# Sixteen-head attentions with half-row score products and interleaved passes, and a feed-forward in one program

### What does this kernel compute?

```python
def _L1_ffn_ref(x, w1_w, w1_s, w2_w, w2_s, h1_w, h1_s, h2_w, h2_s, w3_w, w3_s):   # 128 -> 512 -> 512 -> 512 -> 128
    h = jax.nn.silu(_tlin(x, w1_w, w1_s)) * _tlin(x, w2_w, w2_s)
    h = jax.nn.gelu(_tlin(h, h1_w, h1_s), approximate=False)
    h = jax.nn.gelu(_tlin(h, h2_w, h2_s), approximate=False)
    return _tlin(h, w3_w, w3_s)
...
# _L1_attn_a_ref: causal softmax attention, 16 heads, a slope of the position per head (ALiBi), then Wo
# _L3_attn_b_ref: softmax attention over the block of 128 tokens itself and the one on either side, |i - j| <= 128, with biases
...
x = x + _L1_attn_a_ref(_layernorm(x, axis=-1), L1_attn_a_Wq, ...)
x = x + _L1_ffn_ref(_layernorm(x, axis=-1), L1_ffn_w1_w, ...)
x = x + _L1_attn_b_ref(_layernorm(x, axis=-1), L1_attn_b_w_qk, ...)
x = x + _L1_ffn_ref(_layernorm(x, axis=-1), L1_ffn_w1_w, ...)
...
x = x + _L3_attn_b_ref(_layernorm(x, axis=-1), L3_attn_b_Wq, ...)
```

### What does the change do?

In the attentions six of the nine products stay, so a head needs 48 rows (54 with slopes, 57 with the maximum), and of four heads two lie in rows 0 to 63 and two in rows 64 to 127 (`LANES`). A score of the first pass and one of the second, always of different halves, are asked next to each other; the masks of both follow them. Slopes come by a transfer and no longer from GpSimd. The feed-forward is one unrolled program for its four blocks, in which the last product of a block stands behind the first ones of the next.

```diff
@@ l1_ffn
-        with nc.Fori(0, NTOK - BLK + 1, BLK) as tb:
-            with stage(nc, "g_ready", "g_done", "a_done", "h1_ready", "h1_done", "h2_ready", "h2_done", "y_ready", "added") as (...):
...
+        UP_BANK = (5, 6, 7, 4)
...
+                def gates(b):
                     for c in range(C):
...
+                        if b:
+                            pe.wait_ge(h1_done, C * (b - 1) + c + 1)
+                        nc.tensor.matmul(PS[:, c, :], W["L1_ffn_w1"][:, blk(c, P)], k.XN[:, blk(b)], start=True, stop=True).then_inc(s_ready, 1)
+
+                def ups(b):
                     for c in range(C):
...
+                        if b:
+                            pe.wait_ge(h2_done, C * (b - 1) + C)
+                        if b and c == C - 1:
+                            pe.wait_ge(added, b)
+                        nc.tensor.matmul(PS[:, UP_BANK[c], :], W["L1_ffn_w2"][:, blk(c, P)], k.XN[:, blk(b)], start=True, stop=True).then_inc(up_ready, 1)
...
+                for b in range(NBLK):
+                    gates(b)
+                    if b:
+                        third(b - 1)
+                    ups(b)
+                    first(b)
+                    second(b)
+                third(NBLK - 1)
...
@@ head_attention
+    masks_first = lambda x: [j for j in range(first[x][1] // P, first[x][2] // P) if (j == first[x][0] if causal else j != first[x][0])]
     SLOTS = 3
     SCALE = 8.0 ** -0.5
-    MROW = 102 if causal else 72
-    RAW, FULL = (102, 105) if causal else (72, 75)
+    LANES, SPLIT = 2, ((0, 0), (0, 1), (0, 2), (1, 0), (1, 1), (2, 0))
+    SLOPES = 6 if causal else 0
+    PLACE = 8 * len(SPLIT)
+    RAW = PLACE + SLOPES
+    FULL = RAW + 3
+    LOADS = LANES * (9 + (2 if causal else 0))
+    lane_rows = lambda lane, n: slice(64 * lane, 64 * lane + n)
+    head_first = lambda t: 2 * (t % 2) + t // 2
+    head_second = lambda t: 2 * (1 - t % 2) + t // 2
     with ExitStack() as st:
         def sb(n, shape, dt=F32):
             return k.sbuf(st, n, shape, dt)
         parts = nc.dram_tensor(pre + "parts", (2, 16, 3, 8, NTOK), BF16).ap()
         lows = nc.dram_tensor(pre + "lows", (2, 3, HG, BLK), BF16).ap()
-        QX, KX = sb("at_qx", [P, 3, HG, SEQ], BF16), sb("at_kx", [P, 3, HG, SEQ], BF16)
...
-                rows = slice(24 * n, 24 * n + 24)
-                sp.dma_start(QX[rows, u % 3, :, :], parts[0, heads, :, :, tokens].rearrange("g c d t -> (c d) g t")).then_inc(LOADED[u % 3], 16)
-                if causal and n == 0 and u < 3:
-                    sp.dma_start(KX[72:96, u, :, :], parts[1, heads, :, :, tokens].rearrange("g c d t -> (c d) g t")).then_inc(LOADED[u], 16)
-                for c in range(3):
-                    rows = slice(24 * n + 8 * c, 24 * n + 8 * c + 8)
-                    sp.dma_start(KX[rows, u % 3, :, :], parts[1, heads, n, :, tokens].rearrange("g d t -> d g t")).then_inc(LOADED[u % 3], 16)
+            tokens = blk(u // 4, SEQ)
+            for lane in range(LANES):
+                heads = slice(HG * (u % 4) + 2 * lane, HG * (u % 4) + 2 * lane + 2)
+                top = 64 * lane
+                for p, (c, _) in enumerate(SPLIT):
+                    sp.dma_start(QX[top + 8 * p:top + 8 * p + 8, u % 3, :, :], parts[0, heads, c, :, tokens].rearrange("g d t -> d g t")).then_inc(LOADED[u % 3], 16)
+                for at, n in ((0, 3), (24, 2), (40, 1)):
+                    sp.dma_start(KX[top + at:top + at + 8 * n, u % 3, :, :], parts[1, heads, 0:n, :, tokens].rearrange("g c d t -> (c d) g t")).then_inc(LOADED[u % 3], 16)
+                if causal:
+                    for g in range(2):
+                        slopes = SLT[0:SLOPES, heads.start + g, :].unsqueeze(1).to_broadcast([SLOPES, 4, SEQ // 4])
+                        sp.dma_start(QX[top + PLACE:top + RAW, u % 3, g, :].rearrange("p (r t) -> p r t", r=4), slopes).then_inc(LOADED[u % 3], 16)
 
         with ExitStack() as early:
             def sb(n, shape, dt=F32):
...
-                    own(pool.memset(QX[64:96, :, :, :], 0.0))
                 else:
-                    own(pool.memset(KX[64:96, :, :, :], 1.0))
+                    own(pool.memset(KX[32:64, :, :, :], 1.0))
+                    own(pool.memset(KX[96:P, :, :, :], 1.0))
             layernorm(k, k.X, k.XN, beside=layer_constants)
 
             with stage(nc, "proj", "v_proj", "high_done", "rest_done", "mid_done", "low_done", "v_out", "own_d", "rows_known", "rows_started", "rows_made", "slopes_cut", "first_rows") as (
...
                                 sp.wait_ge(rows_made, 1)
-                                for slot in range(3):
-                                    sp.dma_start(KX[96:105, slot, :, :], KROWS[96:105, :].unsqueeze(1).to_broadcast([9, HG, SEQ])).then_inc(PLACED, 16)
+                                for lane in range(LANES):
+                                    at = 64 * lane + PLACE
+                                    sp.dma_start(KX[at:at + 9, :, :, :].rearrange("p s g t -> p (s g) t"), KROWS[0:9, :].unsqueeze(1).to_broadcast([9, 6, SEQ])).then_inc(PLACED, 16)
+                                sp.wait_ge(first_rows, 1)
                             load(sp, 0)
 
 
...
                     i, c, e = first[x]
-                    if x == 0 and g == 0:
-                        pe.wait_ge(LOADED[u % 3], 16 * 12 * (u // 3 + 1) + (16 if causal else 0))
+                    lane, g = divmod(head_first(t), 2)
+                    if x == 0 and t == 0:
+                        pe.wait_ge(LOADED[u % 3], 16 * LOADS * (u // 3 + 1))
                         if causal:
-                            pe.wait_ge(PLACED, 48)
-                            if u:
-                                pe.wait_ge(rows_ready, u)
+                            pe.wait_ge(PLACED, 32)
                     if n >= 3:
                         pe.wait_ge(s_maxed, n - 2)
-                    mm = nc.tensor.matmul(PS[:, n % 3, 0:e - c], QX[0:RAW, u % 3, g, blk(i, P)], KX[0:RAW, u % 3, g, c:e], start=True, stop=True)
-                    for j in range(c // P, e // P):
-                        if j == i if causal else j != i:
-                            mm = nc.tensor.matmul(PS[:, n % 3, j * P - c:(j + 1) * P - c], k.identb[:, :], ABOVE[:, 0 if j >= i else 1, :], start=False, stop=True, skip_group_check=True)
-                    mm.then_inc(s_ready, 1)
-
-                def score_turned(u, x, g):
-                    n = N2 * u + HG * x + g
+                    rows = lane_rows(lane, RAW)
+                    mm = nc.tensor.matmul(PS[:, n % 3, 0:e - c], QX[rows, u % 3, g, blk(i, P)], KX[rows, u % 3, g, c:e], start=True, stop=True)
+                    if not masks_first(x):
+                        mm.then_inc(s_ready, 1)
+
+                def score_masks(u, x, t):
+                    n = N1 * u + HG * x + t
+                    i, c, e = first[x]
+                    for j in masks_first(x):
+                        mm = nc.tensor.matmul(PS[:, n % 3, j * P - c:(j + 1) * P - c], k.identb[:, :], ABOVE[:, 0 if j >= i else 1, :], start=False, stop=True, skip_group_check=True)
+                    if masks_first(x):
+                        mm.then_inc(s_ready, 1)
+
+                def score_turned(u, x, t):
+                    n = N2 * u + HG * x + t
                     h, j, c, e = second[x]
-                    if x == opens[h] and g == 0:
-                        pe.wait_ge(LOWERED[h], 16 * (u + 1))
+                    lane, g = divmod(head_second(t), 2)
+                    if x == opens[h] and t == 0:
+                        pe.wait_ge(LOWERED[h], 32 * (u + 1))
                     if n >= 3:
                         pe.wait_ge(exp_done, n - 2)
-                    mm = nc.tensor.matmul(PS[:, 3 + n % 3, 0:e - c], KX[0:FULL, u % 3, g, blk(j, P)], QX[0:FULL, u % 3, g, c:e], start=True, stop=True)
+                    rows = lane_rows(lane, FULL)
+                    mm = nc.tensor.matmul(PS[:, 3 + n % 3, 0:e - c], KX[rows, u % 3, g, blk(j, P)], QX[rows, u % 3, g, c:e], start=True, stop=True)
+                    if not cuts[x]:
+                        mm.then_inc(st_ready, 1)
+
+                def turned_masks(u, x, t):
+                    n = N2 * u + HG * x + t
+                    h, j, c, e = second[x]
                     for i in cuts[x]:
                         mm = nc.tensor.matmul(PS[:, 3 + n % 3, i * P - c:(i + 1) * P - c], k.identb[:, :], ABOVE[:, 1 if i <= j else 0, :], start=False, stop=True, skip_group_check=True)
-                    mm.then_inc(st_ready, 1)
+                    if cuts[x]:
+                        mm.then_inc(st_ready, 1)
 
                 def values(u, x):
                     h, j, c, e = second[x]
@@ the loop of TensorE
                                 score(p, x, t)
                             if 1 <= p <= UNITS and x < G2:
                                 score_turned(p - 1, x, t)
+                            if p < UNITS and x < G1:
+                                score_masks(p, x, t)
```

(119 more changed lines are left out.)

15 lines of the change are left out of this document (6 added, 9 removed).

### What did one profiled run look like?

One profiled execution on the slowest core, in us unless ns is written; L12 is line 12 of the kernel. 1 busy time (PEld: TensorE's weight loads), 2 busy tenths in 40 slices (PEclk: granted clock), 3 DMA queues, 4 the chain that ended last, 5 costly groups with the idle time before them and its releaser, 6 DMA issues. The chain is left out here.

```text
span 3591.7 us, 55305 instructions
## 1 busy us (share of the span) xinstructions
PE 2869.0 (80%) x21554; PEld 1487.9 (41%) x21554; DVE 1845.0 (51%) x3514; ACT 1412.8 (39%) x2696; POOL 768.1 (21%) x631
## 2 busy tenths in 40 slices
PE   6565878778888599989768888898888778777986
PEld 3454247423367244434422222342333443554555
DVE  5311254388963488711378888202674333536643
ACT  4211434532233256632356777422221322234551
POOL 1000007155526300000443340003530001240003
PEclk9776879878879799989889999997999899788997
DMA  2022001121112312000041010000520001023202
GB/s 109 15 63 74 0 12 50 34 77 66 46 26 68 101 31 42 16 0 0 13 70 30 15 19 1 0 0 17 135 58 0 1 1 47 17 61 73 46 16 67
DMA packets 86474, 136.33 MB, mean 38 GB/s; under 512 B 13319, under 2 KB 52199, under 8 KB 84947
## 3 DMA queue, kind: packets, MB, share of 16 engines
q1 hardware_dynamic: 79187, 118.50, 13.2%
q0 software_dynamic: 7040, 14.43, 1.5%
HBM read 106.81 MB, written 25.85 MB: 37 GB/s over the span
## 5 line engine op out<-in xcount | busy, mean ns | idle before, releaser
L1608 ACT ACTIVATE at_pt<-PS 128x384 f32<-128x384 f32 (+3 forms) x704 | 288.4, 456 | 236.0 <-PE PS L1520 200.4
L1658 DVE TENSOR_REDUCE at_mp<-PS 128x1 f32<-128x384 f32 (+3 forms) x640 | 313.3, 537 | 113.3 <-PE PS L1508 96.9
L1505 PE MATMUL PS<-at_kx,at_qx 72*128 72x384 bf16 (+5 forms) x640 | 218.9, 347 | 65.8 <-DMA at_kx<-L_attn_a_parts 26.8
L1518 PE MATMUL PS<-at_qx,at_kx 105*128 105x512 bf16 (+5 forms) x704 | 214.1, 314 | 8.1 <-ACT at_pt L1608 6.3
L4164 DVE CUSTOM_DVE_ANT_0 PS<-PS,ls_pt 128x1024 f32<-128x1024 f32 x128 | 153.9, 1239 | 19.4 <-ACT ls_pt L4017 16.1
L4017 ACT ACTIVATE ls_pt<-PS,ls_far 128x512 f32<-128x512 f32 x256 | 154.8, 686 | 21.3 <-PE PS L3838 16.4
L2289 DVE TENSOR_TENSOR_SCAN mb_ring<-PS,mb_ring 128x1024 f32<-128x1024 f32 x64 | 146.6, 2290 | 17.5 <-POOL mb_ring L2228 6.7
L2244 PE MATMUL PS<-mb_ring,ident 128*128 128x512 f32 x256 | 148.5, 733 | 6.0 <-DVE mb_ring L2294 6.0
L2273 ACT ACTIVATE PS<-mb_dt,mb_a 128x1024 f32<-128x1024 f32 x64 | 71.6, 1118 | 176.4 <-DVE mb_ring L2289 171.3
L1520 PE MATMUL PS<-at_above,identb 128*128 128x128 bf16 x704 | 133.5, 222 | 0.0
L989 ACT ACTIVATE mx_h<-PS,small_L 128x128 f32<-128x128 f32 x312 | 89.0, 368 | 112.3 <-PE PS L873 112.3
(11 more groups left out here) (805 smaller groups left out, 6556.4 us busy)
## 6 DMA issues: line engine op xcount, KB each, us to landing
rw_arena<-rw_v_rows SPq DMA_DIRECT2D x32, 512.0 KB, 4.6
dl_arena<-in_fir_bank SPq DMA_DIRECT2D x32, 256.0 KB, 3.2
lnA<-mb_rows SPq DMA_DIRECT2D x16, 512.0 KB, 3.6
XN<-mb_rows SPq DMA_DIRECT2D x16, 512.0 KB, 3.6
ffn_place<-in_ffn_L SPq DMA_DIRECT2D x4, 1152.0 KB, 16.9
at_qx<-L_attn_a_parts SPq DMA_DIRECT2D x24, 192.0 KB
at_kx<-L_attn_a_parts SPq DMA_DIRECT2D x72, 64.0 KB
at_qx<-L_attn_b_parts SPq DMA_DIRECT2D x24, 192.0 KB
```

What stands on the lines that cost most here:

```text
L1505: mm = nc.tensor.matmul(PS[:, n % 3, 0:e - c], QX[0:RAW, u % 3, g, blk(i, P)], KX[0:RAW, u % 3, g, c:e], start=True, stop=True)
L1518: mm = nc.tensor.matmul(PS[:, 3 + n % 3, 0:e - c], KX[0:FULL, u % 3, g, blk(j, P)], QX[0:FULL, u % 3, g, c:e], start=True, stop=True)
L1608: nc.scalar.activation(PT[:, y % SLOTS, g, 0:e - c], PS[:, 3 + n % 3, 0:e - c], ACT.Exp, scale=SCALE).then_inc(exp_done, 1)
L1658: nc.vector.tensor_reduce(best, sc, AX.X, ALU.max).then_inc(s_maxed, 1)
```

### How fast was the old version?

| what | value |
|---|---|
| three runs, median | 3609.73 us (3588.77 to 3612.39) |
| the profiled execution: its own time, its span | 3593.44 us, 3591.7 us |
| PE, weight load, DVE, ACT, POOL busy | 80%, 41%, 51%, 39%, 21% |
| causal attention, first score to last exponential | 1243.5 to 1542.6 us |
| window attention, first score, last exponential ends | 3247.0 us, 3471.8 us |
| a score of 384 columns, 102 rows and 72 rows | 351 ns, 353 ns |
| causal set-up: GpSimd's clear of `at_qx`, the layer norm's last ACT instruction | ends at 1203.3 us, ends at 1197.9 us |
| PE in the 256 matmuls each of `h1` and `h2` | 111.2 us, 111.2 us |

### What was predicted before the run?

The prediction took TensorE to bound the attentions and feed-forward, with VectorE binding the causal attention after the change. Its terms, 30 + 20 + 5 + 25 = 80 us, gave 3530 us, range 3490 to 3572.

### Did it help?

Run time went up by 0.68%.

The changed kernel takes 3630.37 us (median of 17 runs, 3612.56 to 3644.62) against 3607.09 us before (17 runs); the ratio is 1.0068, with a 95% interval of 1.0051 to 1.0085. It is 0.7% slower, where 3530 us was forecast. The profiled execution of the changed kernel has a span of 3624.1 us, 32.4 us more than before.

The account below looks back on a forecast made before the run.

Parts of the forecast that it names:

- TensorE was said to be the limit: Middle of the attentions: TensorE busy 92% and 98%, VectorE and ScalarE with slack, so only fewer or overlapping columns help.
- each pair costs its longer member: Neighbouring scores of both passes run side by side, saving 6 us per causal unit and 3.6 us per window unit.
- split masks among its risks: Attentions: split masks and additional small loads cost some waits, part of the case that stays at 3605 us.
- The first and the last unit of each attention were to gain nothing: Both attentions: these units have only one pass, so 0 gain; seven units of each have both passes.
- The causal attention was to gain 30 us: Causal attention: 42 us from overlapping scores, counted as 30 because VectorE then binds, busy 82% already.
- the window attention 20: Window attention: 25 us from overlapping scores, counted as 20; VectorE has room at 76% busy.
- The causal set-up was to lose 5 us: Causal set-up: without a GpSimd clear ending 5.4 us late, and with fewer rows loaded, 5 us less time.
- The feed-forward was to gain 25 us: Feed-forward: one program removes drain and barrier between blocks, 4 us at each of three joints in two calls.
- If the two halves did not overlap: Opposing case: attentions lose what the feed-forward gains, time stays at 3605 us; chance of within 1% 0.12.

### Why was the prediction wrong?

The main cause: in both attentions the scores now fill 48 to 57 rows and run in one half of TensorE's rows, but the masks behind them still take all 128 rows. After a matmul of the one form, TensorE starts to load the weights for the other form only some 0.1 us after the last column has gone in, where between matmuls of the same form the weights are loaded ahead. So each change of form costs 0.10 us. Two changes for each pair of scores, 0.2 us, are more than the overlap of the pair saves (0.17 us for two scores of 384 columns, less for unequal ones). In the window attention, at the full granted clock, a unit with both passes took 25.8 us before and 28.7 after; with the changes and both scores in one half, so without the overlap, it took 32.0. The changes cost about 6 us a unit and the overlap gives 3 back. With the masks split so that each stays in its score's half, and taken in turn, and nothing else changed, the kernel takes 3548.3 us instead of 3630.4: 82 us less, and 1.6% faster than before the change (the feed-forward gives 19.5 us of that). In the kernel before, reading 64 rows in each score takes 4005 us and reading 65 rows 3618 us, with the same order, loads and columns; part of the first is a lower clock, but at the full clock a window unit still takes 38.6 us with 64 rows and 26.1 with 65.

Point by point:

- TensorE was said to be the limit, so that only fewer or overlapping columns help and each pair costs its longer member. The step that failed is the price of a pair: it counted columns alone and left out that the matmuls in front of it and behind it are of another form. A window step with 896 columns takes 0.59 us, where the pace of the kernel before gives 0.39. The forecast named split masks among its risks, but held them for some waits.
- The first and the last unit of each attention were to gain nothing. They lose, since each score with a mask still has its two changes there and none has a partner: in the window attention 5.2 us at the first unit and 12.6 us from the last unit to the end of the stage, in the causal attention 4.7 and 2.8 us (of its 10.1). The loss at the window attention's first unit is the form's: it ran at a clock of 0.50, and with the masks in the halves it took 18.5 us instead of 23.6 at the same 0.50. In its last unit the granted clock fell from 1.00 to 0.54 as well, after a stretch in which TensorE had gone through 57 matmuls in 7 us; before the change it stayed at 1.00 there. Until the clock fell, 2.3 of the 12.6 us were lost (13.3 us against 11.0 for the same work). How much of the other 10.3 is the clock's was not separated.
- The causal attention was to gain 30 us and the window attention 20. Measured: 10.1 us and 40.9 us lost. With the masks in the halves the causal stage is 24.8 us shorter than before, near the 35 us forecast for it with its set-up, and its seven units with both passes are 23.2 us shorter. But the window stage is 278.0 us, the same as before (278.3), and its seven units gained 2.9 us (184.8 against 187.7). So the window term was too large even without the changes of form: TensorE's columns alone did not set the time of a unit there, as it was busy for only 23.0 of 25.6 us. The order of time of the run with split masks shows where it waits (TENSOR_REDUCE is VectorE's maximum, `at_pt,at_v` the values):

```profile
3300.35 1.95 DVE L1732 TENSOR_REDUCE at_mp<-PS 128x1 f32<-128x384 f32 x4 [1.10 <-PE PS L1599]
3300.96 0.09 PEld L1566 LDWEIGHTS PS<-at_kx,at_qx 48*128 48x128 bf16 x1 [0.21 <-DVE at_mp L1732]
...
3301.45 0.12 PEld L1611 LDWEIGHTS PS<-at_pt,at_v 128*9 128x9 f32 x8
3301.45 0.83 PE L1611 MATMUL PS<-at_pt,at_v 128*9 128x384 f32 x8
3302.21 0.09 PEld L1566 LDWEIGHTS PS<-at_kx,at_qx 48*128 48x128 bf16 x1 [0.64 <-DVE at_mp L1732]
```

  There are three PSUM banks for four heads. The fourth pair (3300.96) waits for the first maximum, the values (3301.45) stand behind the fourth pair, and the next scores (3302.21) behind the values, so TensorE and VectorE hand the work to each other and neither is full. Masks that have no partner also take two half matmuls for one whole. Both are read from the trace; no run changed the number of banks, so what holds this unit is argued and not shown.
- The causal set-up was to lose 5 us. It lost 1: from the start of the layer norm to the first score 56.9 us before and 55.8 after. GpSimd's clear is gone, but the trace puts the first score's wait (until 1250.6 us) down to the barrier that ends the stage, and SyncE comes to it only after it has issued nine more stores of the cut parts, from 1243.9 to 1249.7 us.
- The feed-forward was to gain 25 us, 4 at each of six joints. The mechanism was right and the term somewhat too large: the old blocks came every 41.2 us (the first block's last addition at 1608.9, the fourth's at 1732.5), against 37.7 us of TensorE's own pace (88 fp32 passes of 0.429 us), so a joint was 3.5 us. The new feed-forward alone took the kernel from 3608.4 to 3589.0 us, 19.5 us.
- If the two halves did not overlap, and the split masks cost some waits, the time was to stay at 3605 us. They do overlap: both scores of a pair start 3 to 4 ns apart, and with both in the same half the kernel takes 3738 us. Of those 108 us about half is the overlap, 3.3 us for each window unit and 4.5 for each causal one at the full clock; the rest came with the lower clock of that run (two window units took 53 us at 0.50, where the later ones took 32 at 1.00).

The Trainium skill, "TensorE: Matmul & The Clock Gate", section "Part 3: Packing small matmuls — row/col tiling", says that matmuls in different row groups start about 4 ns apart; the trace agrees, with 3 to 4 ns in nearly all pairs. The same section says in one place that weights are loaded beside matmuls in flight only when the row groups differ (another sentence there allows it through a background weight buffer as well). Here the measurement differs from the first and decides: in the kernel before, the weights of a full-row mask are loaded at the moment its full-row score starts (both at 3294.59 us), and the wait appears when a half-row matmul and a full-row one meet.

### What carries over to other kernels?

Before packing small matmuls into parts of the rows, look at what stands between them on TensorE: every matmul that still needs all the rows puts a change of form in front of it and one behind it, 0.10 us each here, and that is as long as some 230 columns at the pace of the kernel before (1,280 columns in 0.56 us). Bring all matmuls of the inner loop into the same form, even at twice the number of mask matmuls (82 us here), or keep the score above 64 rows if they cannot be. And compare the number of instructions in a stretch, not TensorE's busy time: it showed 39.8 of 40 us in the window attention, while the matmuls in them went from 438 to 394.

### What did the runs show of the hardware that was not expected?

- In these kernels the form goes by the number of rows, also with nothing beside the matmul: scores of 64 rows, alone in the lower half, pay the changes to and from full-row masks (4005 us), and scores of 65 rows do not (3618 us).
- A lower clock can come on top. In stretches full of such changes TensorE counts as busy for 99% of the time, yet the granted clock was 0.50 (both scores in one half, first two window units with both passes) and 0.52 and 0.63 (64 rows in the kernel before). 0.50 of full speed is the lower of its two levels (1.2 of 2.4 GHz). With both scores in one half the clock stood at 0.50 from the first unit on and rose to 1.00 only at the end of the second unit with both passes, with TensorE counted as busy for 99% before the rise; the later units do the same work at 1.00, as do six of seven in the changed kernel. So the changes of form alone do not fix the clock, and no run shows what does. The lower clock took both of these runs further up than their changes of form alone were forecast to (3738 us where at most 3695 was expected, 4005 where at most 3850 was).
